# Two-layer attention and gate kernel: another order of score steps and maximum tiles in a group, and other slots for the small work

**Trace summary.** The page is one execution under the profiler, slowest core; times in us unless marked ns, Lnnn a source line. Parts: engine busy times, 40 slices in busy tenths (PEclk is TensorE's granted clock), DMA queues, the critical chain, the costliest instruction groups (busy, mean ns, idle before and its releaser), DMA issues.

```text
span 1594.7 us, 52082 instructions
## 1 busy us (share of the span) xinstructions
PE 1464.4 (92%) x22426; PEld 942.1 (59%) x22426; DVE 1253.4 (79%) x1923; ACT 937.3 (59%) x1354; POOL 482.8 (30%) x647
## 2 busy tenths in 40 slices
PE   4989998999999999888999999976799999999996
PEld 3868784445455454346888888865444545545543
DVE  7656746998988898737888888886699898898861
ACT  4645554776776777763444444431477677677674
POOL 2544551335344344331000000000133533433434
PEclk9999998999999999998999999997799999999998
DMA  3468821524515335023122212334552451452401
GB/s 115 145 134 186 212 74 63 125 58 110 125 45 152 83 84 156 3 67 113 34 81 80 81 57 74 84 85 85 83 124 59 105 130 45 126 109 59 108 4 54
DMA packets 119973, 148.21 MB, mean 93 GB/s; under 512 B 10720, under 2 KB 92768, under 8 KB 119392
## 3 DMA queue, kind: packets, MB, share of 16 engines
q1 hardware_dynamic: 119744, 144.88, 35.8%
HBM read 93.19 MB, written 50.86 MB: 90 GB/s over the span
## 4 chain that ended last, share of the span: by engine, by line
PE 77%; DVE 13%; issue 4%; DMA 2%; ACT 2%; POOL 1%; SPq 1%; POOLq 0%; DVEq 0%; ACTq 0%
PE ps L1482 15%; PE ps L1534 15%; PE ps L1556 14%; PE ps L801 12%; PE ps L837 9%; DVE max_in L1371 6%; PE ps L812 4%; PE ps L1457 3%; PE ps L823 2%; PE ps L1487 1%; ACT a_probs L1343 1%; PE ps L1447 1%; PE ps L771 1%; DVE f_hT L475 1%; DVE f_beats L687 1%
## 5 line engine op out<-in xcount | busy, mean ns | idle before, releaser
L1371 DVE TENSOR_REDUCE max_in<-ps 128x2 f32<-128x1024 f32 (+3 forms) x768 | 700.1, 948 | 133.0 <-PE ps L1482 78.8
L1343 ACT ACTIVATE a_probs<-ps 128x1024 f32<-128x1024 f32 (+3 forms) x768 | 597.9, 809 | 258.9 <-PE ps L1534 255.6
L1482 PE MATMUL ps<-a_stack 96*32 96x512 bf16 (+5 forms) x5736 | 408.8, 329 | 36.9 <-DVE max_in L1371 18.2
L1534 PE MATMUL ps<-a_stack 99*32 99x512 bf16 (+3 forms) x6144 | 387.4, 329 | 10.1 <-DMA a_stack<-maxT 3.5
L1556 PE MATMUL ps<-a_probs,a_v 128*17 128x512 f32 (+3 forms) x3072 | 321.0, 491 | 5.9 <-POOL a_probs L1276 1.9
L1482 PEld LDWEIGHTS ps<-a_stack 96*32 96x32 bf16 (+1 forms) x5736 | 163.4, 97 | 248.7 <-issue 96.9
L801 PE MATMUL ps<-f_xT,f_up 128*128 128x512 f32 x1152 | 290.0, 403 | 11.9 <-DVE f_xT L633 4.4
L1276 POOL TENSOR_SCALAR_AFFINE_SELECT a_probs<-a_probs 128x512 f32<-128x512 f32 x256 | 166.4, 650 | 366.9 <-ACT a_probs L1343 364.3
L801 PEld LDWEIGHTS ps<-f_xT,f_up 128*128 128x128 f32 x1152 | 217.3, 193 | 64.4 <-DVE f_hid L651 6.3
L1534 PEld LDWEIGHTS ps<-a_stack 99*32 99x32 bf16 x6144 | 122.4, 96 | 124.3 <-DVE max_in L1371 40.9
L1487 PE MATMUL ps<-causal,ident_b 128*32 128x32 bf16 (+2 forms) x3820 | 185.5, 187 | 0.0
(11 more groups left out here) (99 smaller groups left out, 1316.6 us busy)
## 6 DMA issues: line engine op xcount, KB each, us to landing
a_stack<-qk_parts SPq DMA_DIRECT2D x384, 128.0 KB
qk_parts<-f_parts SPq DMA_DIRECT2D x32, 768.0 KB, 5.9
values<-f_v_out SPq DMA_DIRECT2D x16, 544.0 KB, 4.3
a_v<-values SPq DMA_DIRECT2D x64, 136.0 KB, 2.7
gate<-f_g_out SPq DMA_DIRECT2D x16, 512.0 KB, 3.0
a_g_in<-gate SPq DMA_DIRECT2D x32, 256.0 KB, 3.8
f_x_in<-in_x SPq DMA_DIRECT2D x8, 512.0 KB, 4.6
a_x_old<-in_x SPq DMA_DIRECT2D x16, 256.0 KB, 2.9
```

What stands on the lines that cost most here:

```text
L1343: nc.scalar.activation(probs[:, at:at + 2, 0:w], pair_at(("E", no), w), ACT.Exp).then_inc(exp_done, 1)
L1371: nc.vector.tensor_reduce(max_in[:, gn % 2, piece, 2 * p:2 * p + 2, i], pair_at(("M", no), w), AX.X, ALU.max).then_inc(max_taken, 1)
L1482: ins = nc.tensor.matmul(out[c:c + strip], q_stack[g][0:PRODUCTS, head, i * P + c:i * P + c + strip], keys, start=True, stop=True)
L1534: ins = nc.tensor.matmul(out[c:c + VW], k_stack[g][0:PRODUCTS + MAXROWS, head, j * P + c:j * P + c + VW], q_stack[g][0:PRODUCTS + MAXROWS, ...
```

**Starting point.**

| | before |
|---|---|
| median of 3 runs | 1599.39 us (1599.32 to 1604.68) |
| profiled execution, its own time | 1596.45 us |
| its span in the trace | 1594.7 us |
| PE busy | 1464.4 us (92%) |
| DVE busy | 1253.4 us (79%) |
| ACT busy | 937.3 us (59%) |
| POOL busy | 482.8 us (30%) |

**Reference program.**

```python
for layer in (0, 1):            # x: (4, 1024, 256) f32, 16 heads of width 16
    xn = layernorm(x)
    q, k, v = projections(xn)   # layer 0: ternary weights; layer 1: W_attn with biases
    scores = where(causal, q @ k.T * 0.25, lowest)
    s = out_projection(softmax(scores) @ v)
    g = silu(ffn(xn))           # layer 0: ternary gated; layer 1: silu gate, 2 of each 4 kept
    x = x + s * g
```

**Modification.** The score steps and the maximum tiles of a group are the same ones in another order. The split of the next group's maxima goes from slot 15 to 17 and their turn and load from 18 to 20. Of a batch's four output projections, the last one goes from slot 22 to 18 of head group 0, and the first two go one slot earlier in head group 3 (19 to 18, 23 to 22). The turn back of the attention result and its split go two slots earlier.

```diff
-STEPS = [(0, j) for j in (0, 3, 1, 2)] + [(1, j) for j in (4, 3, 2, 6, 0, 7, 5, 1)]
+STEPS = [(0, j) for j in (0, 2, 1, 3)] + [(1, j) for j in (2, 4, 1, 7, 3, 6, 5, 0)]
-PIECES = [(4, 1), (6, 1), (7, 0), (3, 0), (5, 1), (7, 1), (1, 0), (4, 0), (0, 0), (5, 0), (6, 0), (2, 0)]
-
-MAX_SLOT = 18
-SMALL_WORK = {(0, 12): ("o", 2), (0, 22): ("o", 3), (3, 19): ("o", 0), (3, 23): ("o", 1)}
+PIECES = [(0, 0), (3, 0), (7, 1), (2, 0), (5, 1), (5, 0), (1, 0), (4, 0), (4, 1), (6, 0), (6, 1), (7, 0)]
+
+MAX_SLOT = 20
+SMALL_WORK = {(0, 12): ("o", 2), (0, 18): ("o", 3), (3, 18): ("o", 0), (3, 22): ("o", 1)}
 for _g in range(GROUPS):
     SMALL_WORK[_g, MAX_SLOT] = ("m", (_g + 1) % GROUPS)
...
-TURN_SLOT, BACK_SLOT, HIGH_SLOT = 10, 14, 16
+TURN_SLOT, BACK_SLOT, HIGH_SLOT = 10, 12, 14
 NEXT_HALF = 8
 WEIGH_LAG = 3
-SPLIT_MAX_SLOT = 15
+SPLIT_MAX_SLOT = 17
```

**Forecast.** It took TensorE and VectorE to limit each other (chain 77% PE, 13% DVE), booked nothing for order or projections, and added 8 us of stall: 1599 + 8 = 1607 us, between 1584 and 1636 us.

**Outcome.** Run time went up by 1.7%.

The changed kernel takes 1626.91 us (1626.23 to 1632.65, 4 runs) against 1601.2 us: a ratio of 1.0166, 95% interval 1.0135 to 1.0197. It is slower, by about 26 us. The traced executions have spans of 1594.7 us before and 1624.5 us after, at the same mean granted clock of 0.973, so 29.8 us are to be found there (the medians differ by 25.7 us).

A forecast was written before the change was run, and what follows sets the result against it.

The forecast's parts named there:

- the late turn outruns its slack: At group ends, the maxima's turn-to-score path needs about 6.2 us against 5.1 us left; TensorE stands about 1.1 us.
- the stall comes at 30 group starts: TensorE would stand about 1.1 us at each of 30 group starts, 33 us at most.
- three quarters of the stall would not show: Of at most 33 us at group starts, a quarter, 8 us, stays: small transfers, and VectorE catches up while TensorE stands.
- the new order costs nothing: Score steps and maximum tiles within a group: about the same larger demand of TensorE and VectorE, so nothing booked.
- the projections cost nothing: Output projections moved to other slots: nothing booked, since they only change places.
- The other side: Fewer full PSUM banks save about 0.6 us of TensorE's waiting in 32 groups: 1580 us; chance 0.30 for over 0.5% faster.

**Why the prediction was right on the direction, and why its size was too small.**

**The main cause.** The change begins the turn of the next group's maxima two slots later, and the path behind it doesn't get shorter. From the turn's start to the first score of the next group, the turn, the copy, four DMA issues and the last landing take about 5.7 us, while TensorE mostly has only 4.8 to 5.2 us of other work in the four slots left; before, it had 6.3 us or more, except at the last group start of each layer. At six of the group ends the missing work is that of an output projection, which the change moves from behind the turn to before it. TensorE's score matmuls wait 21.8 us for this load in the changed kernel and 3.5 us before. With turn, split and projections back in their old slots and all else as changed, this wait is 2.4 us and the kernel takes 1608.7 us beside 1600.0 us for the kernel before; with all of the change it takes 1626.9 us beside 1601.2 us. With nothing but the turn and the split moved in the old order, the kernel takes 1617.8 us beside 1598.0 us. With the turn one slot earlier than the change has it, the wait is 6.5 us and the time 1616.0 us. The new order alone costs 0.2%, and order and earlier turn back together 0.5%.

**That the late turn outruns its slack: right, with two sizes a little off.** The prediction subtracted the two lost slots from the 6.6 us between turn and score, and found about 5.1 us of work for a path of about 6.2 us, so a stall of 1.1 us. In the same group of the changed kernel the path is 5.7 us, the work 4.9 us and the stall 0.8 us; the other new stalls are 0.5 to 1.25 us. The path was 0.5 us too long because the landing was borrowed from a 136 KB transfer, at 2.4 us; the last 6 KB from `maxT` take 1.8 to 1.9 us from the start of their issue. The Trainium skill, SBUF — State Buffer, in "The DMA setup-cost knee", puts a roughly fixed 2 us on every DMA whatever its size; by that rule a small transfer saves little, and the trace agrees with 1.89 us.

**That the stall comes at 30 group starts: too many.** 22 waits for the load are recorded, 21.8 us in all. Two of them, 2.5 us each at the last group start of each layer, were there before at 1.7 and 1.8 us; the other 20 are new. Of the remaining eight group starts the list names a wait for the load at none. Six of them have the work to cover it: at the end of a batch's last head group the second output projection, in slot 22, keeps TensorE busy for 1.2 us or more between turn and score.

**That three quarters of the stall would not show: wrong, and this is the term that was mis-sized most.** The prediction took 33 us at most and kept 8, since VectorE would catch up while TensorE stands. The bound was too high, as the wait grew by 18.3 us, and the share kept was far too small. With turn and projections at their old slots, the load's wait is 19.4 us smaller than in the changed kernel and the time about 18 us smaller: next to nothing was absorbed, as far as intervals of some 6 us either way can tell. With only the turn and the split moved in the old order, the waits for the load and for the split grew by 19.1 us and the time by 19.8 us. TensorE is the busiest engine, at 90% of the span, and catching up by VectorE brings nothing unless TensorE would have waited for it later. In the changed kernel TensorE waits for VectorE's maxima longer than before, not shorter: 39.4 us against 20.4 us. About 10 us of this rise come with the new order alone. The reserve that was counted on did not pay.

**That the new order costs nothing: nearly right.** The order alone measures 1602.7 us against 1598.0 us, a ratio of 1.0023 with an interval from 1.0000 to 1.0046; order and earlier turn back together 1.0048 (1.0023 to 1.0073). Equal sums of work per slot pair were good enough to say that no large gain or loss lies there, and blind to some 10 us more of waiting for VectorE's maxima.

**That the projections cost nothing, since they only change places: wrong.** A batch's last output projection goes from slot 22, behind the turn, to slot 18, before it, and takes its 1.2 us or more out of the time that covers the load. At the six group ends that this concerns the changed kernel waits 6.0 us for the load in all. The kernel with the late turn, but the projection still in slot 22, waits at none of them. This is read from the two traces; the projection was not moved by itself.

**The other side did not come.** The prediction's opposite case, 0.6 us less waiting for VectorE in each group, needed shorter waits for the maxima; they got longer.

The time, 1626.9 us, lies in the range of 1584 to 1636 us and 20 us above the likeliest case of 1607 us.

**What stays open.** The earlier turn back lengthens VectorE's joining and negation of the maxima (below). Undoing it alone gave 1629.4 us, no gain, but that kernel has 9.4 us of new waits of its own for GpSimd's split and subtraction. With turn, split and projections back and the long negation kept, all that is left of the loss is half a per cent, so its cost lies within that; its share is not known.

**What to carry to other kernels.**

Measure a serial hand-off by its parts up to the landing, and the work that the waiting engine still has behind its start. A hand-off moved later takes time from that slack, and so does other work moved from behind its start to before it. On the busiest engine of this kernel a missing microsecond per group was paid nearly in full, group after group. When a slot is moved, look at what the other engines run in the same slot, and move work onto another issuing queue only if that engine has the issue time to spare: here two issues on ScalarE removed the load's wait and cost 23 us.

**What the runs showed of the hardware that was not expected.**

A small operation on VectorE can take as long as one on GpSimd beside it. In the changed kernel's timelines of the two engines:

```profile
471.62 1.32 DVE L1379 SCALAR_TENSOR_TENSOR max_tmp<-max_in 128x32 f32<-128x32 f32 x1
```

```profile
471.61 1.28 POOL L1289 TENSOR_TENSOR a_attn<-a_attn_raw,a_attn 128x512 fp32r<-128x512 f32 x1 [2.73 <-ACT a_attn L1331]
```

The joining of the two halves of the maxima takes 1.32 us instead of 0.19 us and ends at 472.94, just behind the subtraction at 472.89. Both read two operands from SBUF. The Trainium skill, SBUF — State Buffer, in "SBUF: two separate sides", says that a VectorE operation with two SBUF inputs and a GpSimd operation that reads SBUF contend for one pair of ports: whichever starts first holds it for its whole instruction, and the other blocks. The trace agrees: GpSimd's subtraction starts first, and the 32 operations of line 1379 take 20.8 us against 6.2 us before. It is not the main cost here: where it was kept, with turn, split and projections back in their old slots, the kernel took 1608.7 us.

A DMA issued by ScalarE holds that engine about 0.68 us (two in 1.40 us), as SyncE's take 0.64 us each, and behind the issues its next exponential began 1.5 us after the copy had ended.
